# The first attention with its operands padded to all 128 rows, by pairs of heads

**Profiler page.** How to read it: one execution, slowest core, us unless ns; L and a number is a source line. 1 busy time by engine, 2 the same in 40 slices (tenths; PEclk the granted TensorE clock), 3 DMA queues, 4 the chain that set the end, 5 groups by cost and what they waited for, 6 DMA issues and landing times. The chain is left out here.

```text
span 3328.2 us, 44464 instructions
## 1 busy us (share of the span) xinstructions
PE 2744.8 (82%) x14581; PEld 1582.8 (48%) x14581; DVE 1670.8 (50%) x3341; ACT 1217.0 (37%) x1930; POOL 1104.1 (33%) x678
## 2 busy tenths in 40 slices
PE   5688888874899746359999769699999999999697
PEld 3233333332666526335555458445555555555444
DVE  3655555512666432245666455556666666666311
ACT  1244444430667412114443223144434444344321
POOL 2000000001444321326666510155555555555300
PEclk7555555556778869769999979799999999999899
DMA  1100010003111027300000000000000000000100
GB/s 37 22 10 11 11 15 5 1 5 114 40 28 29 8 62 209 107 11 2 2 2 1 2 20 20 14 3 2 1 3 1 2 1 1 3 1 1 37 0 13
DMA packets 75905, 71.40 MB, mean 21 GB/s; under 512 B 19932, under 2 KB 63398, under 8 KB 75798
## 3 DMA queue, kind: packets, MB, share of 16 engines
q1 hardware_dynamic: 62054, 51.81, 6.0%
q0 software_dynamic: 4336, 10.44, 1.1%
q10 hardware_dynamic: 9408, 7.74, 0.8%
HBM read 46.24 MB, written 16.78 MB: 19 GB/s over the span
## 5 line engine op out<-in xcount | busy, mean ns | idle before, releaser
L1104 POOL TENSOR_TENSOR L_attn_prob_sum<-L_attn_prob_sum,L_attn_probs 128x1024 f32<-128x1024 f32 x288 | 683.1, 2372 | 268.9 <-ACT L_attn_probs L1330 264.8
L1330 ACT ACTIVATE L_attn_probs<-L_attn_scores 128x1024 f32<-128x1024 f32 x384 | 393.3, 1024 | 624.9 <-PE L_attn_scores L1165 621.7
L1384 DVE TENSOR_REDUCE L_attn_part_max<-L_attn_work 128x1 f32<-128x512 f32 x768 | 521.1, 691 | 193.1 <-PE L_attn_work L1145 188.6
L787 DVE TENSOR_REDUCE L_attn_part_max<-L_attn_slots 128x2 f32<-128x1024 f32 x256 | 302.0, 1219 | 268.6 <-PE L_attn_slots L654 268.6
L1182 PE MATMUL L_attn_outs<-L_attn_probs,L_attn_values 128*64 128x512 f32 x1536 | 414.7, 619 | 0.0
L741 ACT ACTIVATE L_attn_probs<-L_attn_slots 128x1024 f32<-128x1024 f32 x256 | 261.0, 1024 | 366.3 <-PE L_attn_slots L668 366.3
L1145 PE MATMUL L_attn_work<-L_attn_keys,L_attn_queries 128*128 128x512 f32 x768 | 346.6, 455 | 41.1 <-DVE L_attn_queries L1378 27.0
L1162 PE MATMUL L_attn_scores<-L_attn_queries,L_attn_keys 128*128 128x512 f32 x768 | 348.1, 453 | 7.0 <-DMA L_attn_queries_b<-L_attn_max_rows 6.4
L205 POOL MEMSET L_norm_power<- 128x16 f32 x8 | 0.9, 112 | 947.1 <-POOLq L80 734.9
L1165 PE MATMUL L_attn_scores<-L_attn_queries_b,L_attn_keys_b 65*128 65x512 f32 x768 | 306.8, 400 | 0.0
L1145 PEld LDWEIGHTS L_attn_work<-L_attn_keys,L_attn_queries 128*128 128x128 f32 x768 | 147.6, 193 | 293.7 <-DVE L_attn_part_max L1384 201.5
(11 more groups left out here) (305 smaller groups left out, 4187.9 us busy)
## 6 DMA issues: line engine op xcount, KB each, us to landing
L_experts_up<-L_ffn_routed_gate_w SPq DMA_DIRECT2D x48, 128.0 KB
L_experts_up<-L_ffn_routed_up_w SPq DMA_DIRECT2D x48, 128.0 KB
L_experts_down<-L_ffn_routed_down_w SPq DMA_DIRECT2D x48, 128.0 KB
L_attn_keys<-L_stack_k SPq DMA_DIRECT2D x32, 128.0 KB
L_attn_queries<-L_stack_q SPq DMA_DIRECT2D x32, 128.0 KB
L_sorted_x<-L_router_zeros SPq DMA_DIRECT2D x1, 3072.0 KB
L_experts_x_tile<-L_sorted_x ACTq DMA_DIRECT2D x48, 64.0 KB, 2.4
L_sorted_y<-L_experts_y_tile POOLq DMA_DIRECT2D x48, 64.0 KB, 2.1
```

What stands on the lines that cost most here:

```text
L787: nc.vector.tensor_reduce(part_max[n % 2][:, i, :], slots[:, max_place(step) % RING, :, :], AX.X, ALU.max).then_inc(maxed, 1)
L1104: nc.gpsimd.tensor_tensor(prob_sum[b][:, :], probs[:, 0, :] if k == 1 else prob_sum[b][:, :], probs[:, k, :], ALU.add).then_inc(probs_adde ...
L1330: nc.scalar.activation(probs[:, k, :], scores[:, k % 2, :], ACT.Exp, scale=scale).then_inc(exp_done, 1)
L1384: nc.vector.tensor_reduce(part_max[:, k // 2, k % 2:k % 2 + 1], work[:, bank, :], AX.X, ALU.max).then_inc(work_drained, 1)
```

**Starting point.**

| | us |
|---|---|
| median of 3 runs | 3335.03 |
| lowest and highest | 3331.21, 3355.76 |
| the profiled execution, its own time | 3329.72 |
| its span | 3328.2 |
| TensorE busy, share of the span | 2744.8, 82% |
| VectorE busy | 1670.8, 50% |
| ScalarE busy | 1217.0, 37% |
| mean granted TensorE clock | 0.822 |

**Reference program.**

```python
qkv = (x @ W_qkv + b_qkv).reshape(B, T, 3, H, Dh).transpose(2, 0, 3, 1, 4)
q, k, v = (qkv[0], qkv[1], qkv[2])
...
q = q * cos + rotate_half(q) * sin
k = k * cos + rotate_half(k) * sin
scale = 1.0 / np.sqrt(Dh)
attn = jax.nn.softmax(jnp.einsum('bhqd,bhkd->bhqk', q, k) * scale, axis=-1)
out = jnp.einsum('bhqk,bhkd->bhqd', attn, v)
out = out.transpose(0, 2, 1, 3).reshape(B, T, C)
return out @ W_out + b_out
```

**Patch.** Every job gets tiles of its own: two key tiles and one query tile, all 128 rows deep. The first head lies from row 0 and the second from row 64; a key tile holds one head's terms and a row of ones beside zeros, so a product of the full query tile with it gives that head alone. Products that read 24 or 25 rows now read 128. The fills of these tiles stand in the stage before, on ScalarE and VectorE. The value projection stands ahead of the query and key projections, and its bias is added by VectorE instead of by a product. In the attention the value products stand before a score product and one pair of slots later; four buffers replace three, and a reused query tile gets its maximum rows cleared by two transfers.

```diff
-class QuadHeads:
+OPERAND_BUFS = 4
+KEY_TILES = 2
+MAX_ROW = 24
+class PairHeads:
     def __init__(self, st):
         self.parts = {n: st.sb(n, [P, TOKENS], F32R) for n in ("qh", "ql", "kh", "kl")}
         self.values = st.sb("values", [P, TILES, H8, 32])
+        self.keys = [[st.sb(f"keys{k}_{x}", [P, SEQ], F32R) for x in range(KEY_TILES)] for k in range(OPERAND_BUFS)]
+        self.queries = [st.sb(f"queries{k}", [P, SEQ], F32R) for k in range(OPERAND_BUFS)]
...
-        rot_ps = st.ps("rot_ps", [P, 4, HALF])
+        rot_ps = st.ps("rot_ps", [P, 2, HALF])
+        v_ps = st.ps("v_ps", [P, 2, HALF])
+        v_bias = st.sb("v_bias", [P, C])
+        own_row = st.sb("own_row", [P, KEY_TILES])
...
         @block.tensor
         def _(pe):
+            pe.wait_ge(v_loaded, 16 * 2)
+            for t in range(TILES):
+                c = t // 4
+                if c >= 2:
+                    pe.wait_ge(v_added, c - 1)
+                nc.tensor.matmul(v_ps[:, c % 2, (t % 4) * P:(t % 4 + 1) * P], per.x_cols[:, t * P:(t + 1) * P], w[:, 2, :],
+                                 start=True, stop=True).then_inc(v_done, 1)
             pe.wait_ge(loaded, 16 * n_loads)
             def rotate(n):
                 pe.wait_ge(flat_ready, n + 1)
-                if n >= 4:
-                    pe.wait_ge(sin_done, n - 3)
-                nc.tensor.matmul(rot_ps[:, n % 4, :], rot[:, :], flat[:, n % 2, :],
+                if n >= 2:
+                    pe.wait_ge(sin_done, n - 1)
+                nc.tensor.matmul(rot_ps[:, n % 2, :], rot[:, :], flat[:, n % 2, :],
                                  start=True, stop=True).then_inc(rot_done, 1)
             for n, (x, c) in enumerate(steps):
...
                 if n >= 1:
                     rotate(n - 1)
             rotate(len(steps) - 1)
-            pe.wait_ge(flat_ready, len(steps))
-            for t in range(TILES):
-                at = acc_ps[:, t // 4, (t % 4) * P:(t % 4 + 1) * P]
-                nc.tensor.matmul(at, per.ones_row[:, :], b_row[:, :], start=True, stop=False)
-                nc.tensor.matmul(at, per.x_cols[:, t * P:(t + 1) * P], w[:, 2, :],
-                                 start=False, stop=True).then_inc(v_done, 1)
...
+            act.wait_ge(row_made, 1)
+            for x in range(KEY_TILES):
+                for k in range(OPERAND_BUFS):
+                    nc.scalar.activation(heads.keys[k][x][:, :], own_row[:, x:x + 1].to_broadcast([P, SEQ]),
+                                         ACT.Copy).then_inc(blank, 1)
...
-            act.wait_ge(values_set, 2)
-            for c in range(CHUNKS):
-                act.wait_ge(v_done, 4 * c + 4)
-                nc.scalar.activation(heads.values[:, 4 * c:4 * c + 4, :, 0:D8],
-                                     acc_ps[:, c, :].rearrange("p (t h d) -> p t h d", t=4, d=D8),
-                                     ACT.Copy).then_inc(v_copied, 1)
...
         @block.vector
         def _(dve):
+            nc.vector.tensor_copy(own_row[:, :], per.ident[:, MAX_ROW:MAX_ROW + 65:64]).then_inc(row_made, 1)
+            for k in range(OPERAND_BUFS):
+                nc.vector.memset(heads.queries[k][:, :].bitcast(F32), 0.0).then_inc(blank, 1)
+            dve.wait_ge(v_loaded, 16 * 2)
+            dve.wait_ge(values_set, 2)
+            for c in range(CHUNKS):
+                dve.wait_ge(v_done, 4 * c + 4)
+                nc.vector.tensor_tensor(heads.values[:, 4 * c:4 * c + 4, :, 0:D8],
+                                        v_ps[:, c % 2, :].rearrange("p (t h d) -> p t h d", t=4, d=D8),
+                                        v_bias[:, :].rearrange("p (h d) -> p h d", d=D8).unsqueeze(1)
+                                        .to_broadcast([P, 4, H8, D8]), ALU.add).then_inc(v_added, 1)
             for n, (x, c) in enumerate(steps):
...
-def quad_attention_stage(nc, per, name, heads, scale, o_rows):
+def pair_attention_stage(nc, per, name, heads, scale, o_rows):
...
-    BUFS, RING, P_RING = 3, 3, 4
-    TERMS = 3 * D8
-    MAX_ROW = TERMS
+    BUFS, RING, P_RING = OPERAND_BUFS, 3, 4
     LAG = SLOTS + 6
     N = JOBS * SLOTS
-    TURN_AT, SAVE_AT, ROWS_AT = 3, 2, 5
+    TURN_AT, SAVE_AT, ROWS_AT = 3, 1, 5
     with Stage(nc, name) as st:
-        keys = [st.sb(f"keys{k}", [P, SEQ], F32R) for k in range(BUFS)]
-        queries = [st.sb(f"queries{k}", [P, SEQ], F32R) for k in range(BUFS)]
+        keys, queries = heads.keys, heads.queries
...
-        def job_heads(n):
-            return [(e, 32 * (2 * (n % 2) + e)) for e in range(2)]
-        def load_operand(eng, q, tile, terms):
-            b, g = divmod(q, QUADS // BATCH)
+        def product(out, stationary, moving):
+            return nc.tensor.matmul(out, stationary, moving, start=True, stop=True)
+        def keys_of(n, e):
+            return keys[n % BUFS][e]
+        def load_head(eng, n, e, into, terms, landed):
+            b, p = divmod(n, PAIRS)
             cols = slice(b * SEQ, (b + 1) * SEQ)
-            for r in range(4):
-                for i, term in enumerate(terms):
-                    c = 32 * g + D8 * r
-                    eng.dma_start(tile[32 * r + i * D8:32 * r + (i + 1) * D8, :].bitcast(F32),
-                                  heads.parts[term][c:c + D8, cols].bitcast(F32)).then_inc(operands_in[q % BUFS], 16)
-        KEY_TERMS, QUERY_TERMS = ("kh", "kh", "kl"), ("qh", "ql", "qh")
+            c = (2 * p + e) * D8
+            for i, term in enumerate(terms):
+                eng.dma_start(into[64 * e + i * D8:64 * e + (i + 1) * D8, :].bitcast(F32),
+                              heads.parts[term][c:c + D8, cols].bitcast(F32)).then_inc(landed, 16)
+        def load_keys(eng, n, e, landed):
+            load_head(eng, n, e, keys_of(n, e), ("kh", "kh", "kl"), landed)
+        def load_queries(eng, n, e, landed):
+            load_head(eng, n, e, queries[n % BUFS], ("qh", "ql", "qh"), landed)
         @block.sync
         def _(sp):
-            def operands(q):
-                if q >= BUFS:
-                    sp.wait_ge(scores_filled, 2 * SLOTS * (q - BUFS + 1))
-                load_operand(sp, q, keys[q % BUFS], KEY_TERMS)
-                if q:
-                    load_operand(sp, q, queries[q % BUFS], QUERY_TERMS)
+            def operands(n):
+                k = n % BUFS
+                if n >= BUFS:
+                    sp.wait_ge(scores_filled, SLOTS * (n - BUFS + 1))
+                    for e in range(2):
+                        at = 64 * e + MAX_ROW
+                        sp.dma_start(queries[k][at:at + 1, :].bitcast(F32),
+                                     keys[k][0][MAX_ROW + 1:MAX_ROW + 2, :].bitcast(F32)).then_inc(operands_in[k], 16)
+                for e in range(2):
+                    load_keys(sp, n, e, operands_in[k])
+                    if n:
+                        load_queries(sp, n, e, operands_in[k])
             def max_rows_of(n):
                 sp.wait_ge(rows_copied, n + 1)
-                tile = queries[n // 2 % BUFS]
-                for e, r in job_heads(n):
-                    sp.dma_start(tile[r + MAX_ROW:r + MAX_ROW + 1, :].bitcast(F32),
+                for e in range(2):
+                    at = 64 * e + MAX_ROW
+                    sp.dma_start(queries[n % BUFS][at:at + 1, :].bitcast(F32),
                                  max_rows[n % 2][e * QB:(e + 1) * QB, :]).then_inc(rows_in, 16)
-            sp.wait_ge(ones_set, 2 * BUFS)
-            for q in range(BUFS):
-                operands(q)
+            for n in range(BUFS):
+                operands(n)
             for n in range(JOBS):
                 max_rows_of(n)
-                if n % 2 == 0 and n >= 2 and n // 2 + 2 < QUADS:
-                    operands(n // 2 + 2)
-        @block.gpsimd
-        def _(pool):
-            for x in keys + queries:
-                nc.gpsimd.memset(x[:, :].bitcast(F32), 1.0).then_inc(ones_set, 1)
+                if n >= 1 and n + BUFS - 1 < JOBS:
+                    operands(n + BUFS - 1)
...
             def max_slot(m):
                 n, i = divmod(m, SLOTS)
-                q, k = n // 2, n // 2 % BUFS
-                if n % 2 == 0 and i == 0:
-                    pe.wait_ge(operands_in[k], 24 * 16 * (q // BUFS + 1))
+                k = n % BUFS
+                if i == 0:
+                    pe.wait_ge(operands_in[k], 16 * (12 + 14 * (n // BUFS)))
                 wait_for_slot(pe, max_place(m))
                 j, h = divmod(i, 2)
-                for e, r in job_heads(n):
-                    last = nc.tensor.matmul(slots[:, max_place(m) % RING, e, :],
-                                            queries[k][r:r + TERMS, j * P:(j + 1) * P],
-                                            keys[k][r:r + TERMS, h * HALF:(h + 1) * HALF], start=True, stop=True)
+                for e in range(2):
+                    last = product(slots[:, max_place(m) % RING, e, :], queries[k][:, j * P:(j + 1) * P],
```

(54 more changed lines are left out.)

**Predicted.** TensorE at a 0.55 clock was taken to pace the first attention; 192 us from shorter steps plus 23 us in front of it made 215 us less, so 3120 us was predicted, range 3055 to 3215.

**Effect.** New time over old: 0.946, so faster.

| | before | after |
|---|---|---|
| median, us (4 and 4 runs) | 3333.12 | 3157.8 |
| ratio, with its 95% interval | | 0.946 (0.9405 to 0.9514) |
| the profiled execution, its own time | 3329.72 | 3166.37 |
| its span | 3328.2 | 3164.8 |
| mean granted clock | 0.822 | 0.898 |

The account below looks back on a forecast made before the run.

Parts of the forecast that it names:

- the front: Before the first attention's loop: bias products go, value products and fills move, 12 transfers instead of 24; about 23 us less.
- The clock explains the step: First attention: TensorE's products at a granted clock of 0.55 account for the whole 2.35 us step.
- six units of 512 columns: TensorE's work per first-attention step, four products of 512 columns and four of 256: 0.215 / 0.55 x 6 is 2.35 us.
- sized at 1.6 us: First-attention step after the change: 1.29 us of columns at the upper clock plus waits, an estimate, down from 2.35 us.
- all 256 steps: First attention: 256 steps each falling from 2.35 to 1.6 us, 192 us gained.
- 1.29 us of columns: TensorE's cost of a first-attention step's same columns with the clock mostly at its upper level.
- waits would cost some clock: First attention: waits can lower the granted clock, as in a stretch at 81% busy with a clock of 0.80.

**Why the prediction was right, and where its reasons were not.**

**The direction and most of the size were right, and the main cause is the clock.** The prediction said 3120 us; the median is 3157.8. With all operands, tiles and the new order kept, but each score product reading only the 24 or 25 rows that hold terms, the kernel took 3248.9 us: 91 of the 175 us hang on the rows, and the other 84 came with the tiles, the order and the front. In that kernel's trace the granted clock in windows of the loop was 0.50 to 0.59 with TensorE busy 93 to 95% of the time; with 128 rows, most of them zeros, it was 1.00, which is 2.4 GHz instead of mostly 1.2. The value products, which the padding doesn't touch, ran in 1.00 us instead of 1.87. They read 128 rows in every kernel here; what was varied is the rows of the score products.

The Trainium skill's page "TensorE: Matmul & The Clock Gate" (Part 1) says that the clock has two levels and that activity releases the upper one. The traces agree on the levels: the mean of 0.55 before is a mix, 0.50 most of the time and 1.00 for some 3 us behind four transposes over 128 rows at 430.36 us. They don't bear out that being active is enough: with 24 and 25 rows TensorE was busy 95% of a window at 0.50.

```profile
430.00:431.00 1.00, 1.00 (x8) 0.64 (x4) 0.00 (x0) 0.00 (x0) 0.00 (x0) 0.50 0.24 37
...
433.00:434.00 1.00, 0.48 (x6) 0.24 (x10) 0.97 (x5) 0.30 (x1) 0.00 (x0) 1.00 0.00 0
```

**"The clock explains the step" failed, though its sum came out.** The prediction counted the products of a step one after another, six units of 512 columns, and got the 2.35 us of before by dividing by the clock. That it fitted was luck. Its 0.215 us for a product was a mean over 455 products of 1 to 512 columns. And in truth the two heads' products of a pair lay in different rows of the array and ran at the same time: the six products in front of the stage took 1.64 us together at the lower clock, while ten products over 128 rows took 4.41 us at 0.50 to 0.59. The 2.35 us were half of a chain of 4.71 us: maximum product 0.84, reduction 1.22, handoff 0.06, score product 0.72, value products 1.87. The reduction took 1.22 us at either clock. Padding to 128 rows doubled the clock and took the overlap away, so that a pair of score products cost 0.43 to 0.72 us before and 0.46 to 0.67 us after. What became cheaper are the value products and the short links behind a product; the new order helped too.

The same page of the Trainium skill (Part 3, on packing small products) says that products at different row positions run concurrently. The trace of before agrees: one pair alone took 0.79 us and three in a row 1.64, so two more pairs added 0.85.

That the overlap could have been kept was shown by a kernel that reads 64 rows for each head, so that a pair covers all 128 rows together: clock 1.00, 0.24 us for a pair, 1.54 us a step, 3105.7 us, or 52 us faster than the change.

**The step was sized at 1.6 us and is 1.75.** Over 233 steps this is 36 us, nearly the 38 by which the time missed. That the two are so close is partly luck, since other terms were off and cancelled: the prediction took all 256 steps for alike, but the first 22 hold only maximum products and the last 22 only the other scores (those gained 16.0 us with the end of the stage), and in the traces some 11 us were lost again behind the first attention. The prediction added waits to 1.29 us of columns without saying which wait ends last. It is a chain through ScalarE: score product 0.77, exponential 1.02, freed slot 0.06, maximum product 0.67, value products 1.00, which is 3.52 us for two steps. With half of each exponential left out the step fell to 1.57 us, and TensorE was busy without a gap. So VectorE, whose 1.22 us the prediction set beside TensorE's, wasn't the bound, and 1.57 us, not 1.29, is what TensorE's own work costs in this order.

**That waits would cost some clock failed.** The kernel with 64 rows a head kept TensorE busy 81% of the time, and the clock stayed at 1.00 from 110 to 460 us.

**The order of the value products was left out of the sum and is worth about 34 us.** With them put back behind the scores, and all rows covered, the kernel took 3191.85 us. The clock stayed at 1.00; the chain was that of before again, through the reduction, 3.71 us for two steps. Ahead of the scores, the value products run while a score product would wait for the reduction.

**The front was right.** It was forecast at 23 us less; the first maximum product starts 21.0 us earlier and the first score product 25.8 us. From the trace: the projection stage ends some 10 us earlier without the bias products and the value products behind it, the operand fills of 5.5 us are gone from the start of the attention, and 12 transfers land in 9.3 us where 24 took 15.

**What to carry to other kernels.**

Before dividing a step by a clock, look at start-to-start times: products in different rows may already overlap, and a sum that fits may fit by chance. Where the granted clock is low although TensorE never rests, look at how many rows its products cover; let the products that run together cover the array, rather than pad each of them to all of it. In a loop with a ring of slots, write down which wait ends last, link by link; the place of the one long operation in that chain can be worth as much as a shorter operation.

**What was not expected of the hardware.**

Rows of zeros raised the clock: two products at once over 64 rows each, of which 24 or 25 hold terms, ran at 1.00, and the same two over 24 or 25 rows at 0.50 to 0.59.

A copy of two columns on VectorE took 6.91 us. VectorE and GpSimd in the front of the kernel after:

```profile
13.18 6.91 DVE L533 COPY L_qkv_own_row<-identity 128x2 f32<-128x2 f32 x1 [11.95 <-PEq L80]
...
13.14 6.92 POOL L520 MEMSET L_heads_values<- 128x8192 f32 x1 [12.46 <-POOLq L80]
```

The copy began just behind GpSimd's fill of 6.92 us and ended with it, and the fills of the key tiles on ScalarE, which wait for it, began only at 20.12 us. The Trainium skill's page "SBUF — State Buffer" ("SBUF: two separate sides") says that VectorE and GpSimd share a pair of ports which, where both need it, the one that starts first holds for its whole instruction. The two rows agree; the copy without the fill beside it wasn't run. ScalarE's first work for the projection, at 22.20 us in the kernel before, began at 27.70, behind the late fills.
